# Last norm sums from four squared tiles on TensorE, and the first router tile's work moved ahead of the last output products

### What does this kernel compute?

```python
# the mixer, per channel group g: normalise over the group's 512 channels, gate, project and sum
yg = y.reshape(B, L, G, GROUP_SIZE)
var = jnp.mean(yg * yg, axis=-1, keepdims=True)
yn = (yg * lax.rsqrt(var + EPS)).reshape(B, L, I) * norm_weight
yn = yn * jax.nn.silu(gate)
out = jnp.einsum('bli,di->bld', yn, out_proj_w)
...
# the router, on the layer norm of the sum
logits = jnp.einsum('th,eh->te', flat, router_weight) + router_bias
scores = jax.nn.softmax(logits, axis=-1)
topk_w, topk_idx = jax.lax.top_k(scores, K_TOP)
w_sum = topk_w.sum(axis=-1, keepdims=True)
bias_mix = jnp.einsum('te,eh->th', w_dense, expert_bias)
out = flat * w_sum + bias_mix
...
x = x + mixer(_layernorm(x))
x = x + router(_layernorm(x))
```

### What does the change do?

- The norm sums of the last tile are made on TensorE from the four squared channel tiles, 16 accumulating matmuls where 4 stood, and GpSimd's two adds are gone from the tail.
- The statistics of the router's first tile are made on DVE in the last mixer turn, between the second and the third output add. For this the last group of DVE's loop is written out, and the small statistics tiles move to a buffer that the mixer doesn't use.
- On ACT the first router tile is normalised, and its transposes are copied out, ahead of the squares; on TensorE its transposes and raw logits come ahead of the sums, its logits ahead of the first output product, and the four output products stand together. After them TensorE waits for the last output add.
- On DVE the first tile's logits come ahead of the row scale, and its choice between the first and the second output add.

```diff
@@ -823,6 +823,14 @@
                 mm = pe.matmul(bank[5][:, q:q + 1], sq[:, q * P:(q + 1) * P], ones[:, 0:1], start=True, stop=True)
             mm.then_inc(c_norm.sem, 1)
 
+        def norm_sums_of_tiles(pe, it):
+            pe.wait_ge(c_sq.sem, c_sq.at(it, 1))
+            pe.wait_ge(c_ysc.sem, c_ysc.at(it, 1))
+            for q in range(4):
+                for t in range(4):
+                    mm = pe.matmul(bank[5][:, q:q + 1], y[:, t, q * P:(q + 1) * P], ones[:, 0:1], start=t == 0, stop=t == 3)
+            mm.then_inc(c_norm.sem, 1)
+
         def out_product(pe, it, q):
             if q % 2 == 0:
                 pe.wait_ge(c_ylo.sem, c_ylo.at(it, q // 2 + 1))
@@ -1033,7 +1041,7 @@
             dve.scalar_tensor_tensor(out=a, in0=bank[6 + q % 2][:, :], scalar=rs[:, q:q + 1], in1=a,
                                      op0=ALU.mult, op1=ALU.add).then_inc(c_acc.sem, 1)
 
-        def c_dve_turn(dve, g, j, par):
+        def c_dve_turn(dve, g, j, par, tail=False):
             it = g * TILES + j * 2 + par
             u = j * 2 + par
 
@@ -1100,13 +1108,14 @@
             head_values(2)
             conv(5)
             add_out(dve, it, u, 1)
+            if tail:
+                d_dve_stats(dve, 0, first=True)
             add_out(dve, it, u, 2)
             head_values(3)
             add_out(dve, it, u, 3)
 
-        def c_pool_turn(pool, it, last=False):
-            if not last:
-                pool_low(pool, it + TILES)
+        def c_pool_turn(pool, it):
+            pool_low(pool, it + TILES)
             pool.wait_ge(c_sq.sem, c_sq.at(it, 1))
             pool.tensor_tensor(y[:, 0:2, :], y[:, 0:2, :], y[:, 2:4, :], ALU.add).then_inc(c_ssum.sem, 1)
             pool.wait_ge(c_ssum.sem, c_ssum.at(it, 1))
@@ -1210,17 +1219,18 @@
         wT = view(2, P)
         lgT = view(TOK)
         d_sx = view(4, DM)
-        d_stats = view(4, 6)
-        d_mv = view(4, 2)
-        d_vpe = view(4)
-        d_rstd = view(4)
-        d_shift = view(2, 4)
-        d_zero = view(4)
         wr = view(KT, E)
         br = view(E)
         eb = view(DM)
 
         d_z = signal("d_z", 1)
+        d_stats = small[:, 0:24].rearrange("p (q s) -> p q s", q=4)
+        d_mv = small[:, 24:32].rearrange("p (q s) -> p q s", q=4)
+        d_vpe = small[:, 32:36]
+        d_rstd = small[:, 36:40]
+        d_shift = small[:, 40:48].rearrange("p (s q) -> p s q", s=2)
+        d_zero = small[:, 48:52]
+
         d_w = signal("d_w", 64)
         d_stat = signal("d_stat", 9)
         d_rp = signal("d_rp", 3)
@@ -1542,11 +1552,11 @@
             b_turns(pool, b_turn)
             with pool.Fori(0, G) as g:
                 c_pool_group(pool, g)
-            pool.wait_ge(c_proj.sem, c_proj.at(G * TILES - 1, CT + GATES))
             pool.memset(d_zero, 0.0).then_inc(d_z.sem, 1)
             pool.wait_ge(d_z.sem, 1)
             d_pool(pool, 0)
-            c_pool_turn(pool, G * TILES, last=True)
+            pool.wait_ge(c_rms.sem, c_rms.at(G * TILES, 1))
+            pool.tensor_tensor(rr, ms, half_neg[:, :], ALU.pow).then_inc(c_r.sem, 1)
             d_pool(pool, 1)
 
             def d_turn(n, par, first=False, late=False, last=False):
@@ -1622,17 +1632,21 @@
                 with act.Fori(0, 4) as j:
                     c_act_turn(act, g, j, 0)
                     c_act_turn(act, g, j, 1)
+            act.wait_ge(c_proj.sem, c_proj.at(G * TILES - 1, CT + GATES))
+            act.sem_inc(stand, 1)
+            d_act_norm(act, 0, 0, first=True)
+            d_act_x(act, 0, first=True)
             square_gated(act, G * TILES, 1)
             square(act, G * TILES)
             y_high(act, G * TILES, 1)
-            d_act_norm(act, 0, 0, first=True)
+            d_act_raw(act, 0, first=True)
             act.preload_act_table_set("exp_and_others")
-            d_act_x(act, 0, first=True)
+            d_act_exp(act, 0)
             d_act_norm(act, 1, 1, first=True)
-            d_act_raw(act, 0, first=True)
 
             def d_turn(n, par, first=False, late=False, last=False):
-                d_act_exp(act, n)
+                if not first:
+                    d_act_exp(act, n)
                 if not last:
                     d_act_x(act, n + 1)
                     d_act_raw(act, n + 1)
@@ -1691,32 +1705,39 @@
 
             b_turns(dve, b_turn)
             dve.wait_ge(c_init.sem, 3)
-            with dve.Fori(0, G) as g:
+            with dve.Fori(0, G - 1) as g:
                 c_dve_group(dve, g)
                 with dve.Fori(0, 4) as j:
                     c_dve_turn(dve, g, j, 0)
                     c_dve_turn(dve, g, j, 1)
+            c_dve_group(dve, G - 1)
+            with dve.Fori(0, 3) as j:
+                c_dve_turn(dve, G - 1, j, 0)
+                c_dve_turn(dve, G - 1, j, 1)
+            c_dve_turn(dve, G - 1, 3, 0)
+            c_dve_turn(dve, G - 1, 3, 1, tail=True)
             y_add(dve, G * TILES, 0)
             y_add(dve, G * TILES, 1)
             y_gate(dve, G * TILES, 1)
-            dve.wait_ge(c_acc.sem, c_acc.at(G * TILES - 1, 4))
-            d_dve_stats(dve, 0, first=True)
             y_root(dve, G * TILES)
             y_step(dve, G * TILES)
             y_inverse(dve, G * TILES)
             y_low(dve, G * TILES, 0, 1)
             y_low(dve, G * TILES, 1, 1)
             mean_square(dve, G * TILES)
+            dve.wait_ge(d_w.sem, 64)
+            d_dve_logits(dve, 0)
+            row_scale(dve, G * TILES)
             d_dve_stats(dve, 1)
-            row_scale(dve, G * TILES)
-            for q in range(4):
+            add_out(dve, G * TILES, 0, 0)
+            d_dve_choose(dve, 0)
+            for q in range(1, 4):
                 add_out(dve, G * TILES, 0, q)
-            dve.wait_ge(d_w.sem, 64)
-            dve.wait_ge(c_acc.sem, c_acc.at(G * TILES, 4))
 
             def d_turn(n, par, first=False, late=False, last=False):
-                d_dve_logits(dve, n)
-                d_dve_choose(dve, n)
+                if not first:
+                    d_dve_logits(dve, n)
+                    d_dve_choose(dve, n)
                 if not first:
                     d_dve_mixed(dve, n - 1)
                 if not late:
@@ -1783,16 +1804,15 @@
                     c_pe_turn(pe, g, j, 1)
             heads_out(pe, G * TILES, 0)
             heads_out(pe, G * TILES, 1)
-            total_square(pe, G * TILES)
-            norm_sums(pe, G * TILES)
-            out_product(pe, G * TILES, 0)
             d_pe_x(pe, 0, 0, first=True)
-            out_product(pe, G * TILES, 1)
             pe.wait_ge(d_w.sem, 64)
             d_pe_raw(pe, 0)
-            out_product(pe, G * TILES, 2)
+            total_square(pe, G * TILES)
+            norm_sums_of_tiles(pe, G * TILES)
             d_pe_logits(pe, 0, first=True)
-            out_product(pe, G * TILES, 3)
+            for q in range(4):
+                out_product(pe, G * TILES, q)
+            pe.wait_ge(c_acc.sem, c_acc.at(G * TILES, 4))
 
             def d_turn(n, par, first=False, late=False, last=False):
                 if not last:
```

### Where does the old version spend its time?

How to read it: one execution, slowest core, us unless ns; L and a number is a source line. 1 busy time by engine, 2 the same in 40 slices (tenths; PEclk the granted TensorE clock), 3 DMA queues, 4 the chain that set the end, 5 groups by cost and what they waited for, 6 DMA issues and landing times. The chain is left out here.

```text
span 3453.6 us, 80120 instructions
## 1 busy us (share of the span) xinstructions
PE 3213.6 (93%) x27964; PEld 1749.6 (51%) x27964; DVE 2807.4 (81%) x4127; ACT 1939.5 (56%) x2938; POOL 898.7 (26%) x685
## 2 busy tenths in 40 slices
PE   6766777999999999999999999999999999999975
PEld 4555554555555555555555555555555555555543
DVE  8987997888888888888888888887788788888876
ACT  6877776555555555555555555555555555555555
POOL 6665651111121111111111111111111111111124
PEclk9988998999999999999999999999999999999988
DMA  2112115322332233223322332233223222422212
GB/s 76 60 48 67 42 38 185 94 80 80 111 93 80 80 111 93 81 84 114 98 80 88 114 95 87 84 111 93 85 81 115 88 80 80 123 80 80 68 32 87
DMA packets 141140, 299.48 MB, mean 87 GB/s; under 512 B 15008, under 2 KB 60704, under 8 KB 131872
## 3 DMA queue, kind: packets, MB, share of 16 engines
q1 hardware_dynamic: 138912, 290.44, 28.1%
q0 software_dynamic: 2176, 8.39, 0.7%
HBM read 247.93 MB, written 50.86 MB: 87 GB/s over the span
## 5 line engine op out<-in xcount | busy, mean ns | idle before, releaser
L793 PE MATMUL bank<-work 128*128 128x512 f16 x7680 | 1713.4, 379 | 0.0
L793 PEld LDWEIGHTS bank<-work 128*128 128x128 f16 x7680 | 736.5, 98 | 860.7 <-issue 2.5
L1050 DVE SCALAR_TENSOR_TENSOR work<-bank,cw,work 128x488 f32<-128x488 f32 (+2 forms) x1152 | 840.4, 729 | 207.5 <-ACT work L933 136.9
L833 PE MATMUL bank<-work 128*128 128x512 f16 x3120 | 707.9, 380 | 0.0
L938 ACT ACTIVATE work<-work 128x512 f32<-128x512 f32 x384 | 241.6, 629 | 738.1 <-DVE work L1050 737.6
L273 POOL TENSOR_TENSOR work<-work 128x896 f16<-128x896 f32 x72 | 165.1, 2293 | 1756.9 <-ACT work L268 1756.9
L933 ACT ACTIVATE work<-bank,cb,cw 128x512 f32<-128x512 f32 x384 | 297.4, 775 | 548.9 <-PE bank L793 548.9
L833 PEld LDWEIGHTS bank<-work 128*128 128x128 f16 x3120 | 305.8, 98 | 326.5 <-issue 3.6
L1063 DVE TENSOR_TENSOR_SCAN work<-work,eye 128x512 f32<-128x512 f32 x256 | 409.9, 1622 | 0.0
L1033 DVE SCALAR_TENSOR_TENSOR acc<-bank,work,acc 128x512 f32 x260 | 194.0, 746 | 221.1 <-PE bank L833 221.1
L1056 DVE TENSOR_TENSOR work<-bank,dt_tok 128x512 f32<-128x512 f32 x256 | 174.1, 680 | 79.2 <-PE bank L857 79.2
(11 more groups left out here) (149 smaller groups left out, 3535.6 us busy)
## 6 DMA issues: line engine op xcount, KB each, us to landing
work<-in_w_all SPq DMA_DIRECT2D x154, 448.0 KB, 4.4
work<-xt SPq DMA_DIRECT2D x64, 1024.0 KB, 4.8
work<-da SPq DMA_DIRECT2D x128, 512.0 KB, 6.9
w_split<-work SPq DMA_DIRECT2D x72, 320.0 KB, 7.1
work<-w_split SPq DMA_DIRECT2D x24, 512.0 KB, 4.0
wo_split<-work SPq DMA_DIRECT2D x72, 128.0 KB, 7.5
acc<-in_x SPq DMA_DIRECT2D x32, 256.0 KB, 3.1
work<-w_split SPq DMA_DIRECT2D x8, 1024.0 KB, 5.4
```

The costliest lines, as they stand in the source:

```text
L793: mm = pe.matmul(b[:, :], w_g[:, w_part, n, k, :], xT[:, par, x_part, k, :], start=s == 0, stop=s == len(steps) - 1)
L833: mm = pe.matmul(bank[6 + q % 2][:, :], yn[:, y_part, t, q * P:(q + 1) * P], w_o[:, w_part, t, :], start=s == 0, stop=s == len(steps) - 1)
L1050: dve.scalar_tensor_tensor(out=o[:, :, s:], in0=h[:, :, 0:SEQ - s], scalar=cw[:, bass.ds(i, 1), tap], in1=o[:, :, s:], op0=ALU.mult, op1=A ...
```

### What were the times without the change?

| | us |
|---|---|
| median of 3 runs | 3455.29 (3454.4 to 3455.37) |
| the profiled execution, its own time | 3455.58 |
| its span in the trace | 3453.6 |

### What did the forecast say?

It took the tail to be bound by one chain across engines. Transposes 6 us earlier and about 2 us from the early choice made 8 at full clock; a partial dip left 6: 3449.0 us, between 3445.0 and 3453.5.

### What happened to the run time?

New time over old: 0.997, so close to no change.

The changed kernel took 3443.98 us (median of 7 runs, 3442.59 to 3446.2), where the kernel before took 3455.16 beside it: ratio 0.997, 95% interval 0.9959 to 0.9981, so 11.2 us less, with 6.6 to 14.2 us inside the interval. The profiled execution took 3445.06 us, with a span of 3443.4, 10.2 us less than the span before. The forecast was 3449.0, between 3445.0 and 3453.5.

What follows compares the result with a forecast made beforehand.

Steps and rivals of the forecast that it cites:

- The prediction's first sentence: Claimed the change acts on about 35 us of 3455 us, between the last projection and the first full router turn.
- The adds against the new sums: Tail's norm sums: 5.5 us of GpSimd adds leave; sixteen matmuls take 3.7 to 7.5 us where four took 1.87.
- The delay of ScalarE's squaring behind the router's copies: In the tail, the router's first transposes and copies stand ahead of the squaring; 1 us of delay allowed.
- The statistics in VectorE's gaps: First router tile's statistics go into VectorE's idle gaps before the last output adds, costing next to nothing.
- From the sums' end to the second tile's transposes: Four products at 2.75, logits 1 us, choice about 1 us, last add 1 us: 14 us at full clock.
- The stretch up to the transposes: Tail until the next router tile's transposes: they start near 3337.5, 6 us earlier, if the clock stays full.
- partial dip: Likeliest case: TensorE's clock drops partly around the sums and first product, leaving 6 us gained of 8, 3449.0 us.
- The first tile's exponential and choice, done early: Router after the next tile's transposes: the first tile's exponential and choice, already done, save about 2 us more.
- The way to the other side: Half clock from raw logits through two products, squaring held longer: costs 9 to 10 us, near 3457; slower: chance 0.06.

### Why the prediction came near for the tail and missed the time

The changed kernel took 3443.98 us against 3455.16, 11.2 us less (by the spans of the two traces 10.2), and the forecast was 3449.0, between 3445.0 and 3453.5. The main cause of the gain is the order of the router's first tile in the tail, worth about 6.3 us: from the last heads (TensorE's matmuls that open the tail) to the end passed 145.2 us before and 138.85 after. With the sums left in their old form and the rest of the change made, it was 138.84. That kernel took 3445.67 us, and the kernel before with nothing but VectorE's last group written out (below: the loop edit alone) 3451.65. They are 6.0 us apart, and their runs don't overlap. TensorE does the first tile's transposes and raw logits while it waits for the squares, where they stood between the output products before; which of the moves on the four engines pays how much wasn't separated. The second cause, 2.8 us, is VectorE's last group written out with a constant group number. The remaining 1.0 us of the span's difference arose before the last group and is no more than the spread between traces; what the two medians differ by beyond that isn't settled.

- The prediction's first sentence, that the change acts on about 35 us between the last projection and the first full router turn, is the step that failed. The diff writes the last group of VectorE's loop out, and the prediction has no term for it: it stood at nothing, without a reason. With that alone in the kernel the first turn of each pair in that group took 42.05 us instead of 42.75 to 42.77, four times 0.70. With all eight groups written out the kernel took 3425.71 us, 18.3 less than the changed one. With 2.8 us added the forecast would have been 3446.2, inside its own range, at the upper edge of the changed kernel's runs and 2.2 above their median.
- The adds against the new sums: it let 5.5 us of GpSimd's adds leave and put in 3.7 to 7.5 us of matmuls in place of 1.87. Of the 5.5 us, the first 0.9 passed while GpSimd still worked on the router's reciprocal root (the first add began at 3319.24), and the two adds took 2.35 and 2.13. The sixteen matmuls took 6.56 us, most of it at half clock, and the sums ended 16.79 us after the heads where they had ended at 17.31. So the balance near zero at half clock was right: with only the sums changed the kernel took 3454.1 us, as before (3454.65). The new sums as such are worth nothing that can be measured.
- The delay of ScalarE's squaring behind the router's copies, allowed with 1 us: the squares ended 10.18 us after the heads (3312.83 + 1.90 - 3304.55) and before 9.96 (3316.49 + 1.89 - 3308.42), so 0.2 us.
- The statistics in VectorE's gaps, said to cost next to nothing: the last output add of the last turn began 0.2 us after the heads where it had begun 0.3 after them, its wait down from 1.67 to 0.58. Right.
- From the sums' end to the second tile's transposes it counted 14 us at full clock; it was 14.3 (3321.34 to 3335.66). That is two misses that cancel: the logits took 1.95 us at half clock and the products 11.80, together 1.75 us over their terms, while the choice and the last add, counted with 2 us, left TensorE waiting for 0.92.
- The stretch up to the transposes was to give 6 us at full clock, and about 4 with a partial dip of 2; it gave 4.14. The granted clock was 0.76 and 0.72 in the two windows of 10 us there, so a dip it was, but the nearness is in part luck: against the full-clock terms the sums, the logits and the products lost about 4.6 us, and the smaller delay on ScalarE and the smaller wait for VectorE gave about 2 back.
- The first tile's exponential and choice, done early, were to save about 2 us. Against the kernel before, the third tile's transposes came 3.57 us sooner after the second's, and the rest of the router gave 1.38 us back, together 2.2. But that rest was as slow with the loop edit alone and the router in its old order: 96.5 us, against 96.67 with the whole change and 95.29 before. So the new order isn't what lengthened it, and against the kernel with the loop edit alone the early choice saved 3.2 us and the stretch ahead of it 3.3, where 2 and 4 were forecast. The granted clock over the router's last 105 to 109 us was 0.78 with the whole change, 0.77 with the loop edit alone and 0.83 before; why is open.

So the tail was to gain 6 us and gained 6.3, with terms that missed both ways. The way to the other side that it named, half clock from the raw logits through two products and a held-up ScalarE, didn't happen: the clock was full at the raw logits and at half from the sums to the start of the products, and ScalarE was held up by 0.2 us.

Taking GpSimd's adds away also freed VectorE: the two instructions that make the low halves took 2.48 us with no adds beside them, 4.53 with the adds put back into the changed kernel, and 5.32 before. They ended ahead of the sums in each case, so this cost nothing here. The Trainium skill, page SBUF — State Buffer, section "Who interferes with whom", says that a VectorE instruction with two inputs in SBUF contends with a GpSimd instruction that reads SBUF; the trace agrees.

### What carries over to other kernels?

When a diff writes out part of a loop to make room for something, price the writing out as well: compare the first turn of a loop pass with the others, and look for an engine that waits for its own last instruction. Here that was the larger prize: with the other seven groups written out too, the kernel took 3425.71 us, against 3443.98. In a tail that is a chain across engines, filling TensorE's wait with the router's work paid about 6 us, while trading two GpSimd adds for four times the matmuls paid nothing, with the matmuls at half clock.

### What did the runs show of the hardware?

- Register work on VectorE showed as 0.15 to 0.17 us of idle time between dependent convolution steps of 0.70 to 0.74 us, though all the arithmetic was the same: with one register instruction more ahead of each of its 18 steps, a turn's convolutions took 2.46 to 2.51 us each instead of 2.24 to 2.27. VectorE was busy only 81% of the span, and yet 0.70 us per pair of turns reached TensorE through ScalarE's silu.
- TensorE's clock was low where the records have it busy. In the changed kernel it was granted in full from 3310 to 3315 us, where TensorE was busy 2.95 us of 5 by the records. In the next ten it was 0.53 and then 0.50, the lower of its two levels, where the records have it busy throughout with the sums, the logits and the start of the output products. It rose during the products, to 0.95 from 3325 to 3330 us. (Columns: stretch, us, busy us of TensorE, its weight loads, VectorE, ScalarE and GpSimd, granted clock, DMA share, GB/s.)

```profile
3310.00:3315.00 5.00, 2.95 (x16) 1.26 (x15) 1.06 (x4) 5.00 (x6) 0.00 (x0) 1.00 0.00 0
3315.00:3320.00 5.00, 5.00 (x27) 5.00 (x26) 2.48 (x2) 3.57 (x4) 0.00 (x0) 0.53 0.01 3
3320.00:3325.00 5.00, 5.00 (x20) 3.69 (x20) 1.83 (x6) 0.37 (x1) 1.01 (x1) 0.50 0.00 0
3325.00:3330.00 5.00, 5.00 (x23) 2.23 (x22) 4.97 (x24) 0.38 (x2) 1.41 (x3) 0.95 0.00 0
```
